# Flamingo block on one core: a new engine order in the attention stage, a wide router product, fills on two queues

### What is the reference?

```python
def xattn(q, kv, Wq, Wk, Wv, Wo):       # q: 8x256x256, kv: 8x120x256
    qh, kh, vh = rope(q @ Wq), rope(kv @ Wk), kv @ Wv   # 16 query heads, 4 key heads, 16 wide
    scores = (sum of a key head's 4 query heads) @ kh.T / 16 ** 0.5
    return mean over the 4 key heads of (softmax(scores) @ vh) @ Wo
def ffn(x, gate_w, gate_up, down):      # 8 experts, inner width 1024, 2 picks a token
    w, idx = top_k(softmax(x @ gate_w.T), 2); w = w / w.sum()
    return sum over e of combine[:, e] * (silu(x @ g[e].T) * (x @ u[e].T)) @ down[e].T
x = x + tanh(g_xattn) * xattn(layernorm(x), ctx, Wq, Wk, Wv, Wo)
x = x + tanh(g_ffn) * ffn(layernorm(x), gate_w, gate_up, down)
```

### Which lines change?

- Attention, TensorE: "attend" and "mix values" are cut by token tile j and interleaved; the transpose of the normalised output and the ranks of the routing come later in the loop; keys are projected in sets of 1, 3 and 4 batches, values all at once.
- Router: instead of four products a batch with 8 output columns each, two products with 256 columns put the logits, transposed, into rows 64 to 71 of the transposed output; an identity block in wo carries them through.
- VectorE: the normalisation of batch t stands at the end of iteration t, ahead of the routing's choice and the moments; slots move one iteration later. ScalarE's order changes with it.
- Fills: four on SyncE's queue, four on ScalarE's.
- Pieces 3 to 5 of the weights are requested one batch sooner, and GpSimd raises w_lo right after the third piece is split, at t = 2, and not behind the whole loop.

```diff
@@ -62,13 +62,14 @@
...
 
 SETS = ((0, 1), (2, 3), (4,), (5,), (6,), (7,))
-KEYS = ((0, 2), (2, 5), (5, 8))
+KEYS = ((0, 1), (1, 4), (4, 8))
 SET_OF = {b: g for g, s in enumerate(SETS) for b in s}
 ENDS = {s[-1]: g for g, s in enumerate(SETS)}
...
 
 OT_AT = TB * OW
-RANK_AT = OT_AT + S
+RANK_AT = KVH * A
+KO = KVH * HD + E
 WOG_AT = 160
 
...
@@ -105,7 +106,7 @@
...
         kvw = sb("kvw", [P, NKV])
         wka, wkb, wv, gw, gates = (kvw[:, a:b] for a, b in ((0, 256), (256, 512), (512, 640), (640, 656), (656, 658)))
-        wo = sb("wo", [KVH * HD, D + E])
+        wo = sb("wo", [KO, D + E])
         woT = sb("woT", [P, KC, KVH * HD])
         gc = sb("gc", [P, KC, E])
...
@@ -202,12 +203,12 @@
...
         bank = [misc[:, :], qbank[:, :]] + [sc[:, i, :] for i in range(TB)] + [pT[:, i, :] for i in range(TB)] + [att[:, i, :] for i in range(TB)]
         o_ps = misc[:, 0:TB * OW].rearrange("p (j h d) -> p j h d", j=TB, h=KVH)
-        oT_ps = misc[0:KVH * HD, OT_AT:OT_AT + S]
+        oT_ps = misc[0:KO, OT_AT:OT_AT + S]
 
         def score_ps(j):
             return sc[:, j, 0:KVH * A].rearrange("p (h a) -> p h a", h=KVH)
 
-        rank_ps = misc[:, RANK_AT:RANK_AT + 5 * E].rearrange("p (t e) -> p t e", e=E)
+        rank_ps = sc[:, 0, RANK_AT:RANK_AT + 4 * E].rearrange("p (t e) -> p t e", e=E)
 
         def c(name, n=P):
...
@@ -282,8 +283,8 @@
...
             sp.dma_start(kvw[:, :], kvw_d).then_inc(wkv_in, 16)
             sp.dma_start(heads[:, :], wq_d).then_inc(wq_in, 16)
+            load_xT(sp, 0)
             load_x(sp, 0)
-            load_xT(sp, 0)
             load_x(sp, 1)
             load_xT(sp, 1)
...
@@ -312,11 +313,11 @@
...
                 sp.wait_ge(x2_ready, b + 1)
                 sp.dma_start(out_v[:, TB * b:TB * b + TB, :], x[:, TB * b:TB * b + TB, 0:D]).then_inc(out_init, 16)
-                if 4 <= b <= 6:
-                    load_piece(b - 1)
+                if 3 <= b <= 5:
+                    load_piece(b)
 
             sp.wait_ge(ends_ready, 1)
-            for e in range(E):
+            for e in range(E // 2):
                 end = sp.value_load(ends_i[0:1, e:e + 1], min_val=0, max_val=REGION - P)
                 sp.dma_start(rows_d[bass.ds(end, P), :], x_d[T:T + P, :]).then_inc(fill_rest if e else fill_first, 16)
...
@@ -400,13 +401,14 @@
...
                 if t in (1, 2):
                     split_low_first(t)
+                if t == 2:
+                    pool.wait_ge(w_lo_first, 3 * (PIECE // CHUNK))
+                    pool.sem_inc(w_lo, 3)
                 for b in range(B):
                     if SETS[SET_OF[b]][-1] + 2 == t:
...
                 if t - 1 in ENDS:
                     second_norm(ENDS[t - 1])
-            pool.wait_ge(w_lo_first, 3 * (PIECE // CHUNK))
-            pool.sem_inc(w_lo, 3)
             send_rows(B - 1)
 
...
@@ -476,9 +478,9 @@
...
             load_ctx(0)
             act.dma_start(const[:, 0:EARLY_CONST], const_d[:, 0:EARLY_CONST]).then_inc(const_in, 16)
+            act.dma_start(woT[:, :, :], woT_d).then_inc(woT_in, 16)
+            act.dma_start(wo[:, :], wo_d).then_inc(wo_in, 16)
             load_ctx(1)
-            act.dma_start(wo[:, 0:D], wo_d).then_inc(wo_in, 16)
-            act.dma_start(woT[:, :, :], woT_d).then_inc(woT_in, 16)
             load_ctx(2)
             act.wait_ge(wkv_in, 16)
...
@@ -537,23 +539,21 @@
...
 
             place_keys(0)
-            copy_v(1, 0, 2, pT[0:A, 0, 0:2 * KVH * HD])
-            copy_v(2, 2, B, pT[0:A, 1, 0:(B - 2) * KVH * HD])
             exponentials(0, 0)
             exponentials(0, 1)
+            copy_v(1, 0, B, pT[0:A, 1, 0:B * KVH * HD])
             place_keys(1)
             for t in range(B + 1):
+                if t < B:
+                    copy_pT(t, 0)
                 if t >= 1:
                     copy_oT(t - 1)
-                if t < B:
-                    copy_pT(t, 0)
                 if t - 2 in ENDS:
                     second_odds(ENDS[t - 2])
-                if t + 1 < B:
-                    exponentials(t + 1, 0)
                 if t < B:
                     copy_pT(t, 1)
                 if t + 1 < B:
+                    exponentials(t + 1, 0)
                     exponentials(t + 1, 1)
                 if t == 0:
...
@@ -621,6 +621,10 @@
...
                 end_pieces(s)
 
+            act.wait_ge(ends_ready, 1)
+            for e in range(E // 2, E):
+                end = act.value_load(ends_i[0:1, e:e + 1], min_val=0, max_val=REGION - P)
+                act.dma_start(rows_d[bass.ds(end, P), :], x_d[T:T + P, :]).then_inc(fill_rest, 16)
             act.wait_ge(scattered, 16 * 2 * NT)
             act.wait_ge(fill_first, 16)
...
@@ -715,24 +719,27 @@
...
                 mm.then_inc(pT_psum, 1)
 
-            def mix_values(b):
+            def mix_values(b, j):
                 if b >= 1:
                     pe.wait_ge(oT_ready, b)
-                for j in range(TB):
-                    pe.wait_ge(pT_copied, TB * b + j + 1)
-                    for hh in range(KVH):
-                        mm = nc.tensor.matmul(o_ps[:, j, hh, :], probsT[:, hh, P * j:P * (j + 1)], v[:, b, hh, :],
-                                              start=True, stop=True)
-                mm.then_inc(o_psum, 1)
+                pe.wait_ge(pT_copied, TB * b + j + 1)
+                for hh in range(KVH):
+                    mm = nc.tensor.matmul(o_ps[:, j, hh, :], probsT[:, hh, P * j:P * (j + 1)], v[:, b, hh, :],
+                                          start=True, stop=True)
+                if j == TB - 1:
+                    mm.then_inc(o_psum, 1)
 
             def transpose_o(b):
                 pe.wait_ge(on_ready, b + 1)
+                for k in range(KC):
+                    nc.tensor.matmul(misc[KVH * HD:KO, OT_AT:OT_AT + S], gc[:, k, :], xT_all[:, k, S * b:S * (b + 1)],
+                                     start=(k == 0), stop=(k == KC - 1))
                 for j in range(TB):
-                    mm = nc.tensor.transpose(oT_ps[:, P * j:P * (j + 1)], on[:, j, :, :].rearrange("p h d -> p (h d)"),
-                                             ident)
+                    mm = nc.tensor.transpose(misc[0:KVH * HD, OT_AT + P * j:OT_AT + P * (j + 1)],
+                                             on[:, j, :, :].rearrange("p h d -> p (h d)"), ident)
                 mm.then_inc(oT_psum, 1)
 
-            def attend(b):
+            def attend(b, j):
 
                 pe.wait_ge(oT_ready, b + 1)
...
@@ -740,13 +747,9 @@
...
                 else:
                     pe.wait_ge(x2_ready, b)
-                for j in range(TB):
-                    at = TB * b + j
-                    nc.tensor.matmul(att[:, j, 0:D + E], oT[:, P * j:P * (j + 1)], wo[:, :], start=True, stop=False)
-                    for k in range(KC):
-                        mm = nc.tensor.matmul(att[:, j, D:D + E], xT_all[:, k, P * at:P * (at + 1)], gc[:, k, :],
-                                              start=False, stop=(k == KC - 1))
-                mm.then_inc(att_psum, 1)
+                mm = nc.tensor.matmul(att[:, j, 0:D + E], oT[:, P * j:P * (j + 1)], wo[:, :], start=True, stop=True)
+                if j == TB - 1:
+                    mm.then_inc(att_psum, 1)
 
             def ranks(g):
...
@@ -755,8 +758,7 @@
...
                 if g >= 1:
                     pe.wait_ge(slot_ready, g)
-                else:
-                    pe.wait_ge(fills, 4)
+                pe.wait_ge(exp_done, TB * min(SETS[g][-1] + 3, B) - 1)
                 out = rank_ps[:, 0:wide, :].rearrange("p t e -> p (t e)")
                 nc.tensor.matmul(out, ones_bf[:, :], base_bf[:, :, :].broadcast_to([P, wide, E]), start=True, stop=False)
...
@@ -792,34 +793,37 @@
...
             scores(0, 0)
             scores(0, 1)
-            pe.wait_ge(ctx_in[1], 16)
+            project_keys(1, att[:, 0, :], att[:, 1, :])
             pe.wait_ge(ctx_in[2], 16)
-            project_values(2, B, pT[0:A, 1, :])
-            project_keys(1, att[:, 0, :], att[:, 1, :])
+            project_values(0, B, pT[0:A, 1, :])
+            project_q(1)
             pe.wait_ge(const_in, 16)
-            pe.wait_ge(v_ready, 2)
             for t in range(B + 1):
-                if t >= 1:
-                    transpose_o(t - 1)
                 if t + 1 < B:
                     scores(t + 1, 0)
+                if t - 2 in ENDS:
+                    ranks(ENDS[t - 2])
                 if t < B:
                     transpose_probs(t, 0)
                 if t + 1 < B:
                     scores(t + 1, 1)
+                if t >= 1:
+                    transpose_o(t - 1)
                 if t < B:
+                    if t == 0:
+                        pe.wait_ge(v_ready, 1)
                     transpose_probs(t, 1)
-                if t in (0, 2, 4):
-                    project_q(t // 2 + 1)
-                if t >= 1:
-                    attend(t - 1)
                 if t == 0:
```

(69 more changed lines are left out.)

### What did one profiled run look like?

How to read it: one execution, slowest core, us unless ns; L and a number is a source line. 1 busy time by engine, 2 the same in 40 slices (tenths; PEclk the granted TensorE clock), 3 DMA queues, 4 the chain that set the end, 5 groups by cost and what they waited for, 6 DMA issues and landing times.

```text
span 489.5 us, 10749 instructions
## 1 busy us (share of the span) xinstructions
PE 440.3 (90%) x2509; PEld 364.5 (74%) x2510; DVE 208.2 (43%) x570; ACT 198.7 (41%) x389; POOL 221.6 (45%) x178
## 2 busy tenths in 40 slices
PE   7999797787709999999999999999999999999960
PEld 7666565575307888888888888888888888888850
DVE  3555535445801434444443534444344343444430
ACT  2476543320013733463473373346325634632310
POOL 4046572764400851295196196119512942951211
PEclk9988677755857999999999999999999999999996
DMA  8930030321851361145146136114611551121121
GB/s 291 398 138 23 21 111 23 112 80 56 285 203 27 110 194 33 22 133 179 33 116 195 33 108 204 23 32 118 193 33 22 165 157 23 22 33 34 26 34 11
DMA packets 22840, 49.65 MB, mean 101 GB/s; under 512 B 2656, under 2 KB 17184, under 8 KB 19616
## 3 DMA queue, kind: packets, MB, share of 16 engines
q1 hardware_dynamic: 9728, 33.88, 19.7%
q0 software_dynamic: 6432, 8.85, 10.1%
q10 hardware_dynamic: 6656, 6.65, 4.9%
HBM read 38.43 MB, written 12.17 MB: 103 GB/s over the span
## 4 chain that ended last, share of the span: by engine, by line
PE 79%; DVE 5%; DMA 3%; issue 3%; SPq 3%; POOL 2%; ACT 1%; POOLq 0%; ACTq 0%; DVEq 0%
PE sc L846 19%; PE att L866 19%; PE misc L846 10%; PE qbank L846 10%; PE pT L856 6%; PE sc L707 4%; DMA x<-in_x 2%; PE att L745 2%; PE misc L724 2%; PE pT L715 2%; PE att L830 2%; PE att L747 2%; POOL rows_scratch L390 1%; PE qbank L696 1%; SPq L320 1%
## 5 line engine op out<-in xcount | busy, mean ns | idle before, releaser
L866 PE MATMUL att<-dn,hT 128*128 x816 | 113.8, 289 | 1.4 <-DVE hT L1181 1.4
L866 PEld LDWEIGHTS att<-dn,hT 128*128 128x128 f32 x816 | 101.4, 189 | 1.9 <-issue 1.9
L846 PE MATMUL sc<-gu,xT 128*128 x408 | 102.5, 400 | 0.0
L846 PEld LDWEIGHTS sc<-gu,xT 128*128 128x128 f32 x408 | 74.3, 189 | 14.3
L846 PE MATMUL misc<-gu,xT 128*128 x204 | 81.5, 400 | 2.0 <-ACT xT L584 1.6
L846 PE MATMUL qbank<-gu,xT 128*128 x204 | 81.5, 400 | 0.0
L345 POOL TENSOR_TENSOR gu<-wraw,gu 128x2048 f32 x14 | 67.9, 5110 | 30.0 <-ACT gu L490 30.0
L415 POOL CAST idx_s<-xT_all 128x1 int32 x34 | 9.6, 282 | 137.1 <-DVE xT_all L1203 131.4
L419 POOL DMA_INDIRECT out<-xT_all,idx_s x34 | 53.3, 1569 | 27.9 <-POOL idx_s L415 27.9
L1177 DVE TENSOR_TENSOR xT_all<-xT_all,sc 128x512 f32<-128x512 f32 x34 | 23.4, 689 | 89.0 <-ACT xT_all L591 89.0
L1177 DVE TENSOR_TENSOR xT_all<-xT_all,qbank 128x512 f32<-128x512 f32 x34 | 23.4, 689 | 66.9 <-ACT xT_all L591 66.9
(11 more groups left out here) (141 smaller groups left out, 497.5 us busy)
## 6 DMA issues: line engine op xcount, KB each, us to landing
wraw<-in_gu SPq DMA_DIRECT2D x16, 1024.0 KB, 5.4
wraw<-in_dn SPq DMA_DIRECT2D x8, 1024.0 KB, 5.1
xT_all<-rows_scratch ACTq DMA_DIRECT2D x38, 134.0 KB, 2.1
x<-in_x SPq DMA_DIRECT2D x8, 268.0 KB, 11.1
xT_all<-in_xT SPq DMA_DIRECT2D x4, 512.0 KB, 11.2
out<-x SPq DMA_DIRECT2D x8, 256.0 KB
rows_scratch<-in_x SPq DMA_DIRECT2D x8, 134.0 KB, 5.2
area<-in_ctxT ACTq DMA_DIRECT2D x2, 360.0 KB, 8.3
```

Of the source, the lines that this page charges most:

```text
L846: mm = nc.tensor.matmul(bank[2 * hf + n][:, :], xT[:, par, xp, k, :], gu_part(where, wp, k * 2 * I + col, HALF), start=(k == 0 and xp == 0 ...
L866: mm = nc.tensor.matmul(bank[6][:, 0:D], hT[:, hf, hp, j * P:(j + 1) * P], dn_part(where, wp, (hf * JH + j) * D, D), start=(hf == 0 and j ...
```

### How fast was the old version?

| what | value |
|---|---|
| median of 3 runs | 489.72 us (488.97 to 492.34) |
| profiled execution, own time | 491.36 us |
| its span in the trace | 489.5 us |
| TensorE busy | 440.3 us (90%) |
| VectorE / ScalarE / GpSimd busy | 208.2 / 198.7 / 221.6 us |
| mean granted TensorE clock | 0.91 |

### What happened to the run time?

New time over old: 0.9642, so faster.

| what | before | changed |
|---|---|---|
| median, first measurement | 490.73 us (4 runs) | 475.04 us (469.25 to 478.36, 4 runs) |
| ratio | | 0.9642, 95% interval 0.9545 to 0.9739 |
| median, second measurement | 490.17 us (7 runs) | 474.04 us (472.90 to 476.06, 4 runs) |
| ratio | | 0.9673, 95% interval 0.9624 to 0.9723 |
| profiled execution and its span | 491.36, span 489.5 | 469.25, span 467.4 |

The profiled execution of the changed kernel is the quickest of its four, so its trace shows more gain (22.1 us) than the medians do (some 16 us). A second trace of the same kernel, with a span of 471.1 us, is used beside it. One of the changed kernel's first four runs (478.36 us), and one of the four of a kernel further down (484.12 us), were in a slower state that the ratios leave out.

The account below looks back on a forecast made before the run. Where the change acts, it took the batch loop (mostly TensorE and its waits) and then the larger routing tail as bounds. 489.7 - 8 (tail) - 1 (half-clock start) - 4 (loop) = 476.7, so 477 us, between 467 and 485.

Parts of the forecast that it names:

- the term for the tail: Routing tail: early semaphore and fills on two queues let the first reads start sooner; up to 10 us, 8 taken.
- The terms for the loop: Loop over batches: new orders fill 4 us of TensorE's 11.8 us wait for the normalisation; wide router product counts 0.
- TensorE's half-clock start of the expert stage: Start of expert work: TensorE's shorter idle may spare part of the half-clock start (granted 0.66, 135 to 160); 1 us.
- The wide router product, forecast 0: Router in the loop: the wide product costs TensorE about what the four narrow ones did; counted 0.

Follow-up runs that it names:

- a kernel further down: Changed kernel with semaphore raised behind the loop and pieces requested as before, fills still on two queues: 478.51 us, ratio 0.9749; 476.52 us without the 484.12 us run.

### Why was the forecast right, and what it had wrong?

The kernel took 475 us, later 474, where 477 (467 to 485) was forecast. The sum held because the term for the tail, its largest, was right. The terms for the loop, 4 us for the new order and 0 for the router product, stood for a gain of about 7 us that needs both parts at once; that they came near it is in part luck.

**The main cause.** The change makes the kernel about 16 us faster, and two parts share it. The early release of the weight loads and the fills on two queues, alone in the kernel before, gave 8.7 us (490.2 to 481.4 us). The new order together with the wide router product, without them, gave 6.7 us (to 483.4 us). The expert stage, some 343 us, is the same within 1 us in the traces of both kernels.

**The tail, forecast 8 us: right.** The step was that piece loads, released only behind the loop, hold up the stores and fills behind them and fill the DMA engines, and that without them the scattered rows would set the end, with the first read of a block of rows at 133 us. With the tail's parts alone the first read went out at 133.22 us and the second at 134.34, against 138.52 and 143.13 before. From the last choice of experts to the first expert product the traces have 25.8 us before, 17.5 us with these parts alone, and 16.2 us with the whole change. With the late release put back and the fills still on two queues it is 23.1 us, so the earlier release and requests, not tried apart, carry 6.9 us of the 9.6; with the fills on one queue as well it is 25.1 us, so the second queue carries 2.0 us. (The medians of these kernels, 478.5 and 474.0 us, lie closer; the loop's own spread from trace to trace, 3.4 us, is in them.) What sets the first read is the first fill: behind the late loads in its queue it took 11.2 us to land, and 9.9 us in the kernel before, where the read went out 0.1 us behind its landing. In the changed kernel it took 2.5 us, and the last scatter, 3.6 us from its start to its landing, set the read, as forecast. The DMA engines' load is a second part: over the tail they are 0.74 busy at 266 GB/s with the late loads and 0.46 at 137 GB/s without, and the fills on ScalarE's queue, which stand behind no load, took 6.1 to 6.8 us with the late loads and 2.8 to 4.3 us with the tail's parts alone. The Trainium skill, on the page "DMA: Bandwidth & Descriptors", section "Latency and other measured facts", says that the fixed cost of a transfer is mostly HBM latency and grows with the load; the fills on ScalarE's queue agree in direction, though no run here tells latency from waiting for a busy engine.

**TensorE's half-clock start of the expert stage, forecast 1 us: 0.6 us or less.** From the first expert product to the end the traces have 343.0 us before and 342.4 and 342.7 us after.

**The loop, forecast 4 us, by filling the waits for the normalised output: reason half right.** The new order with the wide router product gave 6.7 us alone and 7.4 us on top of the tail's parts; but with the narrow products left in, the new order gave nothing, and the kernel took 485.3 us where the tail's parts alone took 481.4. That wait is gone from the trace (11.8 to 0.9 us), and it matters: with the normalisation and the transpose put back in their old places TensorE waits 17.0 us for VectorE in the loop (between the first and the last residual), and the kernel takes 483.3 us, 9 us more. But TensorE's idle time in the loop fell only from 14.1 to 13.4 and 10.5 us in two traces, since the waits for the choice of experts and for ScalarE's copy took its place. What shrank is TensorE's busy time, 69.3 to 53.3 and 60.1 us, at a granted clock of 0.68 before and 0.87 and 0.78 after. Of the 16.6 and 12.8 us by which the loop is shorter in the two traces, 16.0 and 9.2 are TensorE's busy time. The forecast had no term for that.

**The wide router product, forecast 0: the step that failed.** I held that two products with 256 columns cost TensorE what four with 8 did, which is nearly true at equal clock (1.0 against 1.2 us a batch at a clock of 1.00, 1.9 against 2.0 at 0.50), and left it there. With the narrow products back in the changed kernel the clock in the loop is 0.65, TensorE is busy 71.4 us of 78.9, and the kernel takes 485.3 us, 11 us more. Alone in the kernel before, the wide product brings the clock to 0.73 and TensorE's busy time down by 7.7 us, and nothing to the time (ratio 0.9991, 0.9967 to 1.0015), because TensorE's idle time grows from 14.1 to 19.0 us: its wait for the normalised output stays (10.8 and 10.7 us), and the wait for ScalarE's copy of the probabilities grows from 0.2 to 6.3 us. The two parts of the loop's gain need each other: the wide product makes TensorE quicker, and the early normalisation lets the loop use it. Either one missing from the whole change costs 9 to 11 us, more than the 7 us that both add to the tail's parts.

**Why the wide product waits.** It writes the PSUM bank from which VectorE reads the output that it normalises, so it stands behind that wait in both orders. The Trainium skill, on the page "PSUM — Partial Sum Buffer", section "PSUM bank collisions raise a hardware error", says that two engines may not access one bank in the same quadrant of partitions at once; no run here shows a collision, and none tried the product in another bank.

**What stays open.** That the wide product raises the clock is shown in both orders: over eleven traces the clock in the loop was 0.73 to 0.87 in the seven with it and 0.65 to 0.70 in the four without it, and for the wide product alone the mean clock of the whole kernel was 0.916 (median of ten runs) against 0.909 (thirteen runs). How it does so stays open. More idle time is not the difference: the loop with the least of it, but for the filled one, had the lowest clock (7.6 us idle, 0.65), and where the waits of the kernel before were filled with products of 80 columns, TensorE was busy in 97% of the loop, the clock was 0.70, and the kernel took 499.7 us. But a wait can still be where the clock falls: in the changed kernel it fell from 1.00 to 0.50 inside a wait of 4.2 us, and in the filled one while TensorE did not pause. Nor does interleaving attend with mix show a part: without it the kernel takes 474.7 us. The placing of the ranks and the order of the start were not tried by themselves.

### What carries over to other kernels?

Look at the granted clock of a stretch before costing TensorE's part in it; a product that costs the same at equal clock can change the clock, and here that was worth 11 us in one order and nothing in another. When a faster engine gains nothing, look for the wait that grew, and move that producer earlier with it. Transfers that nobody needs yet should not be released into the moment when small transfers end a stage: 3 MB of loads that could have gone out earlier cost 6.9 us of a 23.1 us tail, and the small transfer on which the first read waited stood behind them in its queue. When a read waits for two transfers, look up when each landed.

### What was not expected of the hardware?

- TensorE busy in 89.8 of 92.2 us was granted a clock of 0.70, and two stretches of 4.5 us in which it did not pause at all ran at 0.50; busy in 53.3 of 66.7 us it was granted 0.87. The Trainium skill, on the page "TensorE: Matmul & The Clock Gate", section "HAM oscillation — how this bites in real kernels", ties a falling clock to idle gaps. The trace agrees at one place, where the clock fell to 0.50 inside a wait of 4.2 us; but it also fell, at 37 to 38 us of the filled kernel, with TensorE busy without a pause, and there the measurement decides.
- Ahead of the expert stage, products of 512 columns on a constant had a clock of 1.00 from 112 to 119 us of the changed kernel, TensorE busy throughout; the same kernel's projection of q, of 512 columns too, ran at full clock in one trace (1.96 us) and at about half in the other (3.76 us).
- One program, two traces: at one place of the loop the clock was 1.00 in one and 0.70 in the other, and the last choice of experts came 3.4 us apart. The spread of the changed kernel's runs, 469 to 478 us, may be of that kind; only two of them have a trace.
